# GpSimd instead of ScalarE normalises the gathered rows of a routed expert layer

## What was changed

GpSimd's stream gets two `tensor_scalar` operations a tile, between the gathers of tile j+3 and the scatters of tile j-2; they normalise tile j+2 (x times scale, plus shift). ScalarE keeps the normalise of the first two tiles of a stage and loses the others. `xn` becomes two buffers, taken in turn.

```diff
--- before.py
+++ after.py
@@ -144,7 +144,7 @@
         l_m = sb("l_m", [P, NT])
 
         G = [sb(f"G{k}", [P, SUB, RW]) for k in range(SLOTS)]
-        xn = sb("xn", [P, SUB, D])
+        xn = [sb(f"xn{k}", [P, SUB, D]) for k in range(2)]
         xhi = [sb(f"xhi{k}", [P, FT], F16) for k in range(2)]
         xlo = [sb(f"xlo{k}", [P, FT], F16) for k in range(2)]
         hhi = [[sb(f"hhi{k}{e}", [P, CH, FT], F16) for e in range(2)] for k in range(2)]
@@ -466,6 +466,19 @@
                             in_=O[tile.slot][:, s, :], in_offset=None,
                             bounds_check=N - 1, oob_is_err=False).then_inc(scat[tile.slot], 16)
 
+                def normalise(tile, s):
+
+                    a = G[tile.slot][:, s, :]
+                    if s == 0:
+                        pool.wait_ge(gath[tile.slot], tile.moved())
+                        pool.wait_ge(xt_ready, (tile + -2).done())
+                        if tile.j == 2:
+                            pool.wait_ge(xn_ready, (tile + -1).done())
+                    ins = g.tensor_scalar(xn[tile.k][:, s, 0:D - 1], a[:, 0:D - 1], a[:, D + 1:D + 2], a[:, D:D + 1], ALU.mult,
+                                          ALU.add)
+                    if s == SUB - 1:
+                        ins.then_inc(xn_ready, 1)
+
                 pool.wait_ge(route_ready, 1 + r)
                 pool.wait_ge(rows_out[r], 32 if r == 0 else 16 * (NPAIR // 2))
                 pool.wait_ge(zero_row, 16)
@@ -478,6 +491,9 @@
                         if j >= 1:
                             pool.wait_ge(res_done, (tile + -1).done())
                         gather(tile + AHEAD, idx)
+                    if j + 2 < NJ:
+                        normalise(tile + 2, 0)
+                        normalise(tile + 2, 1)
                     if j >= BEHIND:
                         pool.wait_ge(o_ready, (tile + -BEHIND).done())
                         scatter(tile + -BEHIND, idx)
@@ -566,11 +582,9 @@
 
                 def normalise(tile):
                     act.wait_ge(gath[tile.slot], tile.moved())
-                    if tile.j >= 1:
-                        act.wait_ge(xt_ready, (tile + -1).done())
                     for s in range(SUB):
                         g = G[tile.slot]
-                        ins = nc.scalar.activation(xn[:, s, 0:D - 1], g[:, s, 0:D - 1], ACT.Identity,
+                        ins = nc.scalar.activation(xn[tile.k][:, s, 0:D - 1], g[:, s, 0:D - 1], ACT.Identity,
                                                    bias=g[:, s, D:D + 1], scale=g[:, s, D + 1:D + 2])
                     ins.then_inc(xn_ready, 1)
 
@@ -582,8 +596,6 @@
                     high(tile, 0)
                     if j + 1 < NJ:
                         x_high(tile + 1)
-                    if j + 2 < NJ:
-                        normalise(tile + 2)
                     high(tile, 1)
 
             ffn(0)
@@ -750,7 +762,7 @@
                         if tile.j >= 0:
                             pe.wait_ge(xlo_ready, tile.done())
                         for s in range(SUB):
-                            ins = nc.tensor.transpose(XTP[:, s * P:(s + 1) * P], xn[:, s, :], ident[:])
+                            ins = nc.tensor.transpose(XTP[:, s * P:(s + 1) * P], xn[(tile + 1).k][:, s, :], ident[:])
                         ins.then_inc(xt_ready, 1)
                     if tile.j == -1:
                         warm(5)
@@ -844,7 +856,8 @@
             v.memset(fold[:], -1.0)
             v.memset(upper16[:], 1.0).then_inc(const_dve, 1)
             v.memset(sq[:, 1:2], 0.0)
-            v.memset(xn[:, :, D - 1:D], 1.0)
+            v.memset(xn[0][:, :, D - 1:D], 1.0)
+            v.memset(xn[1][:, :, D - 1:D], 1.0)
             v.memset(ones[:], 1.0)
             v.memset(ones16[:], 1.0)
             v.memset(ones_row[:], 1.0)
```

## What the kernel has to compute

```python
xn  = (x - mean(x)) / sqrt(var(x) + 1e-5)
h   = mod((xn[:, 0] + xn[:, 1]).astype(int32), 8)      # class of the token
sel = {h, (h + 1) % 8}                                 # its two experts
y   = sum over e in sel of 0.5 * (relu(xn @ W1[e] + b1[e]) @ W2[e] + b2[e])
x   = x + 0.5 * y
```

## Baseline

| | us |
|---|---|
| median of 3 runs | 785.21 (775.27 to 789.34) |
| profiled execution, its own time | 776.2 |
| span in its profile | 774.4 |

### One profiled run, no edit

The page is one execution under the profiler, slowest core; times in us unless marked ns, Lnnn a source line. Parts: engine busy times, 40 slices in busy tenths (PEclk is TensorE's granted clock), DMA queues, the critical chain, the costliest instruction groups (busy, mean ns, idle before and its releaser), DMA issues.

```text
span 774.4 us, 15474 instructions
## 1 busy us (share of the span) xinstructions
PE 621.2 (80%) x5193; PEld 490.9 (63%) x5193; DVE 454.0 (59%) x1008; ACT 319.8 (41%) x538; POOL 361.2 (47%) x439
## 2 busy tenths in 40 slices
PE   1296888988889888894799589789788898888992
PEld 0163666777667766783377446678666687677872
DVE  6855555565555645674775894556454556456662
ACT  2544434344333433441699101444433434434440
POOL 2135456456464546543016444365445645456623
PEclk9997999899898989997999968999989989899997
DMA  9991111111111111113502540111111111111200
GB/s 249 301 156 27 30 36 43 32 39 43 32 39 31 31 27 40 25 32 89 131 2 56 106 61 21 29 42 42 36 33 34 43 31 40 32 42 27 34 22 0
DMA packets 46425, 41.88 MB, mean 54 GB/s; under 512 B 6485, under 2 KB 39595, under 8 KB 46354
## 3 DMA queue, kind: packets, MB, share of 16 engines
q1 hardware_dynamic: 35378, 21.65, 12.9%
q0 software_dynamic: 9984, 18.81, 10.5%
q10 hardware_dynamic: 992, 0.44, 0.3%
HBM read 23.93 MB, written 18.74 MB: 55 GB/s over the span
## 4 chain that ended last, share of the span: by engine, by line
PE 57%; issue 11%; another core or an unknown queue 9%; ACT 8%; DVE 7%; DMA 3%; POOL 2%; SPq 1%; POOLq 0%; ACTq 0%; DVEq 0%
PE ps L735 14%; PE ps L717 8%; PE ps L737 8%; PE ps L719 8%; PE ps L718 7%; ACT hhi L559 3%; PE ps L699 2%; PE ps L753 2%; PE ps L798 2%; PE ps L799 2%; ACT xn L573 2%; DVE hlo L971 1%; SPq L342 1%; DMA X<-in_L_attn_x 1%
## 5 line engine op out<-in xcount | busy, mean ns | idle before, releaser
L971 DVE SCALAR_TENSOR_TENSOR hlo<-ps,hhi 128x1024 f16<-128x1024 f32 x156 | 190.9, 1224 | 217.9 <-ACT hhi L559 179.9
L559 ACT ACTIVATE hhi<-ps 128x1024 f16<-128x1024 f32 x156 | 159.2, 1023 | 313.6 <-remote 204.1
L735 PE MATMUL ps<-w2s,hhi 128*128 x1248 | 242.0, 282 | 25.8 <-issue 25.4
L737 PE MATMUL ps<-w2s,hlo 128*128 x1248 | 228.4, 225 | 22.9 <-issue 22.3
L457 POOL DMA_INDIRECT G<-rows,places x156 | 154.3, 989 | 103.7 <-issue 44.2
L717 PE MATMUL ps<-xhi,w1s 128*128 128x256 f16 x624 | 177.7, 285 | 19.5 <-issue 7.5
L719 PE MATMUL ps<-xhi,w1s 128*128 128x256 f16 x624 | 176.9, 283 | 4.9 <-issue 4.6
L718 PE MATMUL ps<-xlo,w1s 128*128 128x256 f16 x624 | 177.2, 284 | 3.6 <-issue 3.3
L735 PEld LDWEIGHTS ps<-w2s,hhi 128*128 128x128 f16 x1248 | 125.7, 101 | 50.9 <-issue 35.1
L737 PEld LDWEIGHTS ps<-w2s,hlo 128*128 128x128 f16 x1248 | 125.5, 101 | 33.3 <-issue 30.9
L464 POOL DMA_INDIRECT x1d<-O,places x78 | 78.7, 1008 | 99.3 <-DVE O L989 80.1
(11 more groups left out here) (217 smaller groups left out, 573.7 us busy)
## 6 DMA issues: line engine op xcount, KB each, us to landing
rows<-X SPq DMA_DIRECT2D x2, 2080.0 KB, 22.3
rows<-X SPq DMA_DIRECT2D x4, 1040.0 KB, 7.9
X<-in_L_attn_x SPq DMA_DIRECT2D x8, 512.0 KB, 7.8
X<-x1d SPq DMA_DIRECT2D x8, 512.0 KB, 7.3
G<-rows,places POOLq DMA_INDIRECT x156
w1r<-in_L_ffn_W SPq DMA_DIRECT2D x1, 2048.0 KB, 10.9
x1d<-O,places POOLq DMA_INDIRECT x78
out<-O,places POOLq DMA_INDIRECT x78
```

What stands on the lines that cost most here:

```text
L559: nc.scalar.activation(hhi[tile.k][e][:], H[e], ACT.Relu).then_inc(hi_done[e], 1)
L735: nc.tensor.matmul(Y[tile.k][:, s, :], hhi[tile.k][e][:, c, tok], w, start=first, stop=False, skip_group_check=True)
L737: ins = nc.tensor.matmul(Y[tile.k][:, s, 0:P], hlo[tile.k][e][:, c, tok], wh, start=False, stop=(e == 1 and c == CH - 1), skip_group_check ...
L971: v.scalar_tensor_tensor(out=hlo[tile.k][e][:], in0=H[e], scalar=0.0, in1=hhi[tile.k][e][:], op0=ALU.max, op1=ALU.subtract).then_inc(lo_do ...
```

## A guess before measuring

TensorE was taken to bound the two expert stages; 1 to 3 us gained from ScalarE and 0 to 5 us lost to GpSimd's lag about cancel, giving 785 us, no change, range 773 to 803 us.

## On the chip

Change in run time: -5.6%.

The change made the kernel faster: 736.27 us median of 10 runs (732.04 to 740.43), against 780.24 us (775.27 to 789.34) for the kernel before, timed beside it on the same chip. The ratio is 0.944, with a 95% interval of 0.940 to 0.948. Ratios here leave out disturbed executions, so they need not equal the quotient of the medians. The profiled execution has a span of 733.8 us, where the one before had 774.4 us.

What follows compares the result with a forecast made beforehand.

Steps and rivals of the forecast that it cites:

- TensorE sets the pace: In the two expert stages TensorE was taken as the limit: busy 44.39 of 50 us in the densest window read.
- ScalarE's relief: In the expert stages, taking the 0.76 us normalise off ScalarE gains 1 to 3 us over both, since ScalarE had time to spare.
- GpSimd's load: In the expert stages, two normalises raise GpSimd from 5.1 to 6.0 to 6.3 us a tile; it fits, 0 to 5 us lost.
- The feared 0.9 us apiece: Rival: GpSimd's normalise slowed by VectorE contention, about 7.2 us a tile, TensorE waits, about 804 us; slower by over 2%: 0.24.

## Afterwards

### Why the prediction was wrong

It forecast no change, 785 us within 773 to 803. Measured were 736.27 us against 780.24 us, a ratio of 0.944 (0.940 to 0.948).

**The main cause.** GpSimd's gathers and scatters, four indirect transfers a tile of 1.0 us with 0.3 us between, ran five to eight in a row without a pause 21 times in the two expert stages. From the fifth in a row on, TensorE got its instructions only every 0.7 us or so, and stood idle between them without waiting for any signal: such gaps cover half of the time of the fifth and later transfers (10.0 of 29.6 us and 21.6 of 33.7 us), and 8.0 of 308.9 us of the first four of all series. Before 14 of the 15 falls of its clock to half in these stages, to 1.2 from 2.4 GHz, lay 1.7 to 3.3 us of such gaps within 5 us. The two normalise operations keep GpSimd from its transfers for 0.9 us a tile, and no series of five is left. With that, the gaps in TensorE's instructions fell from 63.3 to 28.4 us over the two expert stages, and the time at half clock from 75.1 to 6.8 us; the stages together shortened by 39.5 us, nearly all of the span's 40.6 us. The same two operations added alone, into a buffer nobody reads, with ScalarE's normalise and its single buffer kept, took the kernel from 778.27 to 740.82 us. An idle pause of 0.62 us a tile instead of any operation gave 743.88 us against 784.16. With one of the two scatters left out in the second stage alone, that stage's gaps fell from 30.4 to 7.2 us, while the unchanged first stage of the same execution had 38.7 us.

**The step that failed: "TensorE sets the pace".** The prediction took the busiest window that it had read, 150 to 200 us, 89% busy at a clock of 0.97, as TensorE's own pace. Of the ten windows of 50 us from 100 to 350 and from 500 to 750 us, six had clocks of 0.86 to 0.93, and the page's chain of waits gave 11% of the span to "issue" (10% after the change, so most of that share is of another kind or came back). A part of both was not TensorE's own: the change took away 34.9 us of gaps and 68.3 us of time at half clock. Nothing in the sum stood for them. The prediction asked whether GpSimd has time for the new work, and not what GpSimd's present work does to others.

**ScalarE's relief: small, as predicted.** It was put at 1 to 3 us, because ScalarE waited for TensorE after its normalise. Without any normalise the kernel took 778.79 us against 778.27 (ratio 0.990 to 1.031), so the relief is worth at most 1% of the time, some 8 us; a gain of 1 to 3 us is too small for these runs to show. The double buffer is not needed for the gain either: with the single one, and GpSimd's two operations added, the kernel took 740.82 us.

**GpSimd's load: right, and beside the point.** Two operations were put at 0.35 to 0.46 us each, 0.9 to 1.2 us a tile with their gaps; they measured 470 ns each, 0.94 us a tile, with 3.0 us of idle time before all 148 of them. GpSimd kept up: the profile has no wait of TensorE for an `xn` made by GpSimd. The feared 0.9 us apiece did not come; the longest was 728 ns.

**What the clock adds.** TensorE's busy time fell by 24.7 us with the same 5,193 matmuls; the clock accounts for it, as a matmul of the first layer that took 0.27 us at full clock (202.17 us of the trace before) took 0.42 us at half (209.52 us). Its idle time fell by 15.9 us, which makes up the span's 40.6 us: 34.9 us less of gaps, and 19.0 us more of other waits. So a part of the gain went back: TensorE, no longer late, waits 15.7 us more for the fp16 parts that VectorE makes (11.7 to 27.4 us). The Trainium skill, in "TensorE: Matmul & The Clock Gate", Part 1, says that the clock is gated by how busy the array has been. The trace before agrees: the granted clock fell from 1.00 to 0.50 at 206.1 us, after 2.6 us in which TensorE was busy 0.90 us.

**The loading of TensorE's instructions** would be the obvious reason for gaps between instructions that wait for nothing. The larger of the profile's two queues of instruction transfers has 49 of 16 KB, 0.80 MB in all, before and after, 21 and 22 of them in the two stages, one every 12 to 13 us on average; whose instructions they are, the profile does not say. Before, one ran at 198.0 us and the next at 214.2 us, with a run of gaps between them, from 203.7 to 209.5 us. With one scatter left out in the second stage the two stages again had 21 and 22 such transfers, but 38.7 and 7.2 us of gaps: the gaps went with GpSimd's pauses, not with these transfers. The Trainium skill, in "Runtime: NRT & Kernel Launch", section "Instruction fetch mechanics", calls the cost of crossing from one 16 KiB block of instructions to the next mostly hidden. No run here tests that by itself, and nothing here contradicts it.

**Open.** By which path GpSimd's transfers hold up TensorE's instructions, no run here shows. The amount of data alone does not explain it, as the kernel with the idle pause moves the same rows, and neither does the mean rate over a stage, as the change puts the same 156 transfers into 252.8 us instead of 275.6. Whether it is the length of the series or the rate within some microseconds that counts is not settled: after the change, runs of eight transfers that only the normalise breaks up still hold 19.4 us of gaps, in shorter steps (after the change 61 of the 83 steps across a gap are of 0.4 to 0.6 us; before, 40 of 110 are of 0.65 to 0.8). The pauses did not remove all gaps either: with the idle pause of 0.62 us a tile 41.8 us were left.

### What to carry to other kernels

Gaps in an engine that end in "issue", between instructions that need no signal, are a cost like any other: look at what the other engines do at that time before calling the engine the limit. Where GpSimd issues indirect transfers back to back beside a dense stream of matmuls, a pause between them can pay, as long as GpSimd still keeps up: here 0.62 us of waiting and 0.94 us of work a tile both did, and 2.4 us of waiting was too much (789.73 us against 778.27). Put work there that has to be done anyway, and use a dummy operation and a plain wait to find out whether it is the work or the pause that counts.

### What the runs showed of the hardware

- Indirect transfers on GpSimd without a pause go with gaps in TensorE's instruction stream (idle time that no signal explains): 7.2 us in a stage with three a tile, 38.7 us in the one with four, in one execution; in the kernel before, they cover 8.0 of 308.9 us of the first four transfers of a series, 10.0 of 29.6 us of the fifth and 21.6 of 33.7 us of the later ones.
- The step between instructions in such gaps was 0.73 us (205.16 to 205.89 us); 40 of the 110 steps across a gap in the stages before lie between 0.65 and 0.8 us.
- The clock fell to half, at 206.1 us, though TensorE had not stopped: it was busy 0.90 of 2.6 us before, then 5.2 of 6.9 us at half clock.
- A wait for the landing of both gathers of a tile, right after the second was issued, cost 2.4 us a tile; a wait for the first of them cost 0.62 us a tile on average, 1.4 us in each of the 34 tiles in which it came last.
